# A chain of four residual layers on one core: one stream of a mixing step goes from VectorE to ScalarE and TensorE, the last level search takes in the update behind it, and the gate products of the last layer stand one piece earlier

## The chip, the core and the metric

The kernel runs on one core of a Trainium2 chip. Its engines work side by side and meet through semaphores: TensorE (PE) multiplies matrices into eight PSUM banks, VectorE (DVE), ScalarE (ACT) and GpSimd (POOL) work on vectors, SyncE (SP) and POOL issue most of the DMAs. The metric is the device time of one execution in microseconds (us); less is better.

## The reference

The input x is 8 sequences of 128 tokens with 512 features (1024 rows of 512). Four layers run one after another, each of them x = x + ffn(cond(x)):

```python
# layer 1: four streams of 128 features are mixed by a matrix H of 4 x 4 for each token
H_res = sinkhorn_log(H_res_logits)                  # 50 rounds of row and column sums
H_res = (1.0 - g) * I + g * H_res
x_mixed = jnp.einsum('btij,btjc->btic', H_res, x_streams)
y_distributed = jnp.einsum('btc,btn->btnc', y, H_post)
return (x_mixed + y_distributed).reshape(B, T, nC)
...
# layer 2: a linear layer with two routed low-rank parts (8 experts), of a folded weight
result = jnp.einsum('bsi,oi->bso', x, W) + b
scores = jnp.einsum('bsed,bsed->bse', q, k) / math.sqrt(DK)
combined = jnp.einsum('bse,bser,eor->bso', w, h, Bm) * SCALING
...
# layer 3, cond: each value picks one of 8 quantisers by its size
gi = jnp.sum(jnp.abs(x)[..., None] <= thresholds, axis=-1)
x_quant = jnp.clip(jnp.round(x / d) + zp, 0, N_LEVELS - 1)
x_dequant = (x_quant - zp) * d
# layer 3, ffn: the best of 8 experts, a low-rank product
route_weight = jax.nn.one_hot(topk_idx[..., 0], E) * topk_v
out = jnp.einsum('bser,eor->bso', route_weight[..., None] * h, Bw)
```

## The kernel before, in words

Tokens are split into two groups of 512 (g = 0, 1), each of four tiles of 128 tokens (t). Features are split into four pieces of 128 (c); `X[:, c, toks[g]]` is one piece of one group, 128 x 512 in float32. `X3`, the input of layer 3, lies in the memory of `c1`, the streams of layer 1. Every engine has one program written out by hand, and nothing reorders it: an instruction that waits for a semaphore holds back all that stands behind it on its engine.

The part of the program that the change touches begins near its 194th microsecond, when VectorE has closed the last Sinkhorn chain (`close_chain(1)`).

**Mixing.** Stream i of a group is y times its factor (already in `mixed`) plus four products of a stream j and a column of H. For group 0, VectorE makes streams 0 and 1 (`NS_DVE[0]` = 2). For streams 2 and 3 ScalarE makes the four products (`products1`, line 812, into `part`), and TensorE adds them in PSUM by multiplying `mixed` and the four parts with the identity, which turns the tile as well (`product`, line 385, called in `update1`). For group 1 VectorE makes all four streams (`mix_stream`, line 1168, 64 instructions), and TensorE only turns the tiles (line 543). VectorE then adds the four banks to `X` (`update`, line 1030), which lets TensorE start the gate products of layer 2 (`gate2`).

**Layer 2.** `route2` (lines 1204 to 1215) picks two experts on VectorE, TensorE turns the result (`turn`, line 410), ScalarE copies it out (`turned`, line 699), TensorE goes on with `qk2` and `update2` (lines 565 to 599), VectorE scores (`score2`) and weighs (`attend2`). VectorE adds the outcome into `X3` (`update2`, line 1245).

**Layer 3, group 0: a search through the levels.** For each piece the four calls `quantise(0, c)` run over 8 levels. ScalarE and POOL make the level's values (lines 834, 368, 372), VectorE clamps them (`clamp`, line 1253), ScalarE writes a mask into bank 4 or 5 (line 841), and VectorE copies the level over where the mask says so (`pick`, line 1261). A last step writes the piece of `c3` (line 1274).

**Layer 3, group 1: a search through the sizes.** ScalarE writes the sizes |X3| of group 1 (line 868, into `w2_base`). TensorE spreads piece 0 over all partitions (line 644, into the banks `SPREAD_BANK`); pieces 1 to 3 are spread by 24 DMAs of SP and 24 of POOL (line 321 and 378, 8 of each for a piece). For each piece VectorE (`above3`, line 1289) and ScalarE (two instructions, lines 885 and 889) compare 4 quarters with 2 columns of thresholds, which of them by the tables `ABOVE_DVE` and `ABOVE_ACT`. TensorE turns the answers into three tables by small products (`choose3`, line 618: INV, LO and STEP), and `code3` makes c3 on VectorE in four steps (lines 1295, 1299, 1302, 1305) with a rounding on ScalarE between the first two (`round3`, line 894).

**Layer 3, the end.** `gate3` (line 606) multiplies c3 with the gate weights, four products for a piece; after the last piece `route3` (lines 1312 to 1319 and 1215) picks an expert, `turn` and `turned` turn it, `update3` (line 624) makes the four pieces of a group, VectorE adds them (line 1363), and SP stores them.

## Time and profile before

| | |
|---|---|
| median of three runs | 320.11 us (317.5 to 320.42) |
| the profiled execution | 317.89 us |
| its span, first to last instruction | 316.2 us |
| around the span | 1.69 us |
| busy in the span | PE 276.9, DVE 258.4, ACT 116.5, POOL 53.1 us |
| mean granted clock of TensorE | 0.946 of full speed |

The profiled execution lies near the fastest of the runs. Times of the trace are counted from the start of its span. The granted clock has two levels, 1.00 (2.4 GHz) and 0.50 (1.2 GHz); a mean between them is a stretch with some of both.

### The profile page before, as it was taken

Reading aid. Unit: us, or ns where it says so; the run is one execution under the profiler, and the core shown is the slowest. Engines: PE = TensorE matmul, PEld = TensorE weight load, DVE = VectorE, ACT = ScalarE, POOL = GpSimd, SP = SyncE. Lnnn points to the kernel's source line nnn. Section 1 sums busy time; section 2 is a strip of 40 time slices with the busy share of each in tenths; the row PEclk is TensorE's granted clock in tenths of the full one; section 3 lists DMA queues with packets and bytes.
Section 4 is the critical chain, followed back from the end, with each engine's and each line's share of the span. In section 5 each row is a group of like instructions: output and inputs, shape, how many; then the busy total and the mean of one; then the engine's idle time right before and its main releaser. Section 6 shows DMA issues by size and latency. Waiting matters only on the chain. (4 is left out here: it accounts for less than half of the span.)

```text
span 316.2 us, 4551 instructions
## 1 busy us (share of the span) xinstructions
PE 276.9 (88%) x1328; PEld 157.6 (50%) x1328; DVE 258.4 (82%) x1177; ACT 116.5 (37%) x271; POOL 53.1 (17%) x91
## 2 busy tenths in 40 slices
PE   0899999999949999949799999959999997697895
PEld 0443444545636575529775644438474442453461
DVE  0258800899999999999978889999999999878656
ACT  1012303354417643229101000007376886655500
POOL 8200000000000000000000000008354664680000
PEclk9999969999986999996989999996999997999999
DMA  5931690000000000000000000000000000472006
GB/s 162 274 116 22 218 394 4 2 1 1 1 2 1 0 1 2 1 0 0 0 3 0 0 3 1 0 0 0 0 2 1 1 0 0 114 229 61 3 0 265
DMA packets 8121, 14.92 MB, mean 47 GB/s; under 512 B 3240, under 2 KB 3384, under 8 KB 7712
## 3 DMA queue, kind: packets, MB, share of 16 engines
q1 hardware_dynamic: 6480, 11.84, 10.9%
q0 software_dynamic: 1328, 2.78, 3.3%
q8 instruction: 10, 0.16, 0.2%
q14 instruction: 15, 0.12, 0.1%
q10 hardware_dynamic: 288, 0.01, 0.0%
HBM read 9.38 MB, written 2.10 MB: 36 GB/s over the span
## 5 line engine op out<-in xcount | busy, mean ns | idle before, releaser
L368 POOL TENSOR_SCALAR w_base<-c,d_inv 128x512 f32<-128x512 f32 x4 | 3.2, 812 | 203.9 <-DVE c L1245 203.9
L1140 DVE TENSOR_REDUCE sk_s<-Pm 128x16 f32<-128x64 f32 x161 | 33.4, 235 | 1.1
L1144 DVE RECIPROCAL sk_r<-sk_s 128x16 f32<-128x16 f32 x160 | 33.1, 235 | 1.1
L489 PE MATMUL bank<-w_ffn,w_base 128*128 128x512 f32 (+1 forms) x96 | 34.0, 507 | 0.0
L452 PE MATMUL bank<-w,X 128*128 128x512 f32 x64 | 32.5, 637 | 0.0
L1148 DVE TENSOR_TENSOR Pm<-Pm,sk_r 128x64 f32<-128x64 f32 x160 | 30.7, 219 | 1.2
L594 PE MATMUL bank<-X,fold_base 128*128 128x512 f32 x64 | 28.8, 592 | 0.0
L565 PE MATMUL bank<-fold_base,X 128*128 128x512 f32 x64 | 28.4, 592 | 0.0
L1030 DVE TENSOR_TENSOR X<-bank,X 128x512 f32<-128x512 f32 x16 | 10.5, 686 | 19.8 <-PE bank L385 19.7
L489 PEld LDWEIGHTS bank<-w_ffn,w_base 128*128 128x128 f32 x96 | 16.2, 198 | 14.7 <-issue 14.7
L841 ACT ACTIVATE bank<-l,thr_up 128x512 f32<-128x512 f32 x28 | 18.9, 682 | 6.1 <-DVE l L1261 6.0
L618 PE MATMUL bank<-above,chooser 128*32 128x512 bf16 x288 | 17.0, 380 | 4.3 <-ACT above L889 3.4
L594 PEld LDWEIGHTS bank<-X,fold_base 128*128 128x128 f32 x64 | 12.2, 190 | 15.3 <-issue 15.3
L452 PEld LDWEIGHTS bank<-w,X 128*128 128x128 f32 x64 | 11.8, 203 | 14.2 <-issue 14.2
L565 PEld LDWEIGHTS bank<-fold_base,X 128*128 128x128 f32 x64 | 11.9, 190 | 13.4 <-issue 13.4
L385 PE MATMUL bank<-ident,l 128*128 128x128 f32 x128 | 17.7, 294 | 0.0
L1168 DVE SCALAR_TENSOR_TENSOR mixed<-c,H,mixed 128x128 f32<-128x128 f32 x64 | 16.9, 347 | 0.0
L385 PEld LDWEIGHTS bank<-ident,l 128*128 128x128 f32 x128 | 16.8, 210 | 0.0
L395 PE MATMUL bank<-X,w_down 128*128 128x512 f32 x16 | 9.1, 719 | 7.4 <-DMA X<-in_x 7.4
L385 PE MATMUL bank<-w_gate,X 128*128 128x136 f32 x64 | 12.2, 374 | 3.7 <-issue 1.9
L372 POOL TENSOR_SCALAR w_base<-w_base,delta 128x512 f32<-128x512 f32 x16 | 12.7, 805 | 15.6 <-ACT w_base L834 15.2
L385 PEld LDWEIGHTS bank<-w_gate,X 128*128 128x128 f32 x64 | 11.8, 278 | 4.1 <-issue 4.1
(221 smaller groups left out, 515.4 us busy)
## 6 DMA issues: line engine op xcount, KB each, us to landing
w_ffn<-in_w_ffn SPq DMA_DIRECT2D x1, 2304.0 KB, 10.2
out_x<-c SPq DMA_DIRECT2D x8, 256.0 KB, 2.1
X<-in_x SPq DMA_DIRECT2D x4, 256.0 KB, 6.5
X<-in_x SPq DMA_DIRECT2D x1, 1024.0 KB, 10.5
w<-in_w POOLq DMA_DIRECT2D x1, 1024.0 KB, 9.1
w_base<-in_w_base SPq DMA_DIRECT2D x1, 1024.0 KB, 4.9
mixed<-w_base SPq DMA_DIRECT2D x16, 64.0 KB, 2.7
mixed<-w_base POOLq DMA_DIRECT2D x16, 64.0 KB, 2.4
```

Of the source, the lines that this page charges most:

```text
L372: pool.tensor_scalar(level[v], level[v], -ROUND, delta[:, v:v + 1], ALU.add, ALU.mult).then_inc(pooled_done, 1)
L385: last = pe.matmul(dst, lhsT, rhs, start=(i == 0), stop=(i == len(pairs) - 1))
L452: pe.matmul(bank[4 + b % 2][:], X[:, c, b * P:(b + 1) * P], w1[:, c, :], start=(c == 0), stop=False)
L489: last = pe.matmul(bank[fold_bank(k)][:, 0:n1 - n0], lhs, w2_ffn[:, c, n0:n1], start=(c == 0), stop=(c == C - 1))
L565: pe.matmul(bank[t % 2][:], X[:, c, tile_of(g, t)], fold_base[:, c, F:F + QK], start=(c == 0), stop=False)
L594: pe.matmul(bank[c][:], fold_base[:, i, c * P:(c + 1) * P], X[:, i, toks[g]], start=(i == 0), stop=False)
L618: last = pe.matmul(bank[CHOICE_BANK[k]][32 * j:32 * (j + 1), :], chooser[:, 3 * s + k, h, :], above[:, c % 2, h, j, :], start=(h == 0 and ...
L841: act.activation(bank[4 + j % 2][:], ax[:, n % 2, :], ACT.Relu, scale=-1.0, bias=thr_up[:, u - 1:u]).then_inc(m3_done, 1)
L1140: dve.tensor_reduce(sk_s[:, g], src, X_AXIS, ALU.add).then_inc(sk_step[g], 1)
L1144: dve.reciprocal(sk_r[:, g], sk_s[:, g]).then_inc(sk_step[g], 1)
L1148: dve.tensor_tensor(Pm[:, g], Pm[:, g], sk_r[:, g].unsqueeze(2 if by_col else 3).broadcast_to([P, T, NS, NS]), ALU.mult).then_inc(sk_step[ ...
L1168: dve.scalar_tensor_tensor(out=mixed[:, g, t, i, :], in0=c1[:, g * T + t, j, :], scalar=H[:, g, t, i * NS + j:i * NS + j + 1], in1=mixed[: ...
```

## The change

Group 1's last stream (i = 3) is made like the late streams of group 0: ScalarE writes 16 products into `late_part`, in the memory where c3 of group 1 will stand, and TensorE adds them to `mixed` with 20 products. VectorE is left with 48 instructions of mixing. VectorE then adds layer 2 of group 0 first, clamps three levels, and adds layer 1 of group 1 behind that; the first mask of ScalarE waits for this last addition, because it stands in bank 4 or 5.

The additions `update2(1, 0)` and `update2(1, 1)` stand inside `quantise(0, 3)`. ScalarE makes sizes 0 and 1 (now into `X`, group 0's tokens) before and behind its last mask, and sizes 2 and 3 behind its compares of piece 0. The spread goes into banks 7, 6, 0 and 1 and no longer waits for the last pick; of the eight compares of piece 0, VectorE has four and ScalarE four (before: six and two).

`gate3` puts two tiles into one bank, so that `route3` copies and multiplies two at a time. Of group 1, the gate products of pieces 0 and 1 stand one piece earlier, and those of pieces 2 and 3 stand together behind the loop. In group 0's last update, piece 0 is last.

VectorE around the mixing of group 1, before (`c` of line 1245 is X3, `l` and `w_base` are levels):

```order
L1154 SCALAR_TENSOR_TENSOR H<-Pm,g_mix,eye_rest 128x64
L1168 SCALAR_TENSOR_TENSOR mixed<-c,H,mixed 128x128 x64
L1030 TENSOR_TENSOR X<-bank,X 128x512 x4
L1245 SCALAR_TENSOR_TENSOR c<-bank,b,X 128x512 x4
L1253 TENSOR_SCALAR l<-w_base,ends 128x512
L1253 TENSOR_SCALAR w_base<-w_base,ends 128x512 x2
L1261 COPY_PREDICATED l<-bank,w_base 128x512
L1253 TENSOR_SCALAR w_base<-w_base,ends 128x512
L1261 COPY_PREDICATED l<-bank,w_base 128x512
L1253 TENSOR_SCALAR l<-l,ends 128x512
L1261 COPY_PREDICATED l<-bank,w_base 128x512
L1204 TENSOR_TENSOR lg<-bank,lang_bias 128x16 x2
```

and after:

```order
L1167 SCALAR_TENSOR_TENSOR H<-Pm,g_mix,eye_rest 128x64
L1181 SCALAR_TENSOR_TENSOR mixed<-c,H,mixed 128x128 x48
L1259 SCALAR_TENSOR_TENSOR c<-bank,b,X 128x512 x4
L1265 TENSOR_SCALAR l<-w_base,ends 128x512
L1265 TENSOR_SCALAR w_base<-w_base,ends 128x512 x2
L1043 TENSOR_TENSOR X<-bank,X 128x512 x4
L1275 COPY_PREDICATED l<-bank,w_base 128x512
L1265 TENSOR_SCALAR w_base<-w_base,ends 128x512
L1275 COPY_PREDICATED l<-bank,w_base 128x512
L1265 TENSOR_SCALAR l<-l,ends 128x512
L1275 COPY_PREDICATED l<-bank,w_base 128x512
L1217 TENSOR_TENSOR lg<-bank,lang_bias 128x16 x2
```

The 64 instructions of mixing are 48, the addition into X3 stands ahead of the clamps and the one into X behind them.

ScalarE from the turned copy in the last search to the first rounding, before (line 841 is the mask, line 868 the sizes):

```order
L699 ACTIVATE hid2T<-bank 128x512
L834 ACTIVATE l<-c,d_inv 128x512
L841 ACTIVATE bank<-l,thr_up 128x512
L834 ACTIVATE l<-c,d_inv 128x512
L841 ACTIVATE bank<-l,thr_up 128x512 x3
L868 ACTIVATE w_base<-c 128x512 x4
L885 ACTIVATE sq<-bank,thr_col 128x512 x2
L889 ACTIVATE above<-sq 128x512 x2
L894 ACTIVATE w_ffn<-w_ffn 128x512
```

and after (lines 847 and 875):

```order
L838 ACTIVATE l<-c,d_inv 128x512
L847 ACTIVATE bank<-l,thr_up 128x512 x2
L875 ACTIVATE X<-c 128x512
L847 ACTIVATE bank<-l,thr_up 128x512
L875 ACTIVATE X<-c 128x512
L896 ACTIVATE sq<-bank,thr_col 128x512 x2
L900 ACTIVATE above<-sq 128x512
L896 ACTIVATE w_down<-bank,thr_col 128x512
L900 ACTIVATE above<-sq 128x512
L896 ACTIVATE w_down<-bank,thr_col 128x512
L900 ACTIVATE above<-w_down 128x512 x2
L875 ACTIVATE X<-c 128x512 x2
L905 ACTIVATE w_ffn<-w_ffn 128x512
```

Size 0 stands ahead of the last mask, size 1 right behind it, sizes 2 and 3 behind four compares in place of two.

TensorE from the second piece's choice to the end, before (line 606 is `gate3`, line 618 `choose3`, line 624 `update3`):

```order
L618 MATMUL bank<-above,chooser 32x512 x48
L410 MATMUL bank<-ident,hid 128x128 x4
L618 MATMUL bank<-above,chooser 32x512 x120
L606 MATMUL bank<-w_gate,w_ffn 128x136 x4
L618 MATMUL bank<-above,chooser 32x512 x48
L606 MATMUL bank<-w_gate,w_ffn 128x136 x8
L624 MATMUL bank<-hidT,w_out 128x512
L606 MATMUL bank<-w_gate,w_ffn 128x136 x4
L624 MATMUL bank<-hidT,w_out 128x512 x3
L410 MATMUL bank<-ident,hid 128x128 x4
L624 MATMUL bank<-hidT,w_out 128x512 x4
```

and after (lines 610, 622 and 628):

```order
L622 MATMUL bank<-above,chooser 32x512 x48
L414 MATMUL bank<-ident,hid 128x128 x4
L622 MATMUL bank<-above,chooser 32x512 x24
L610 MATMUL bank<-w_gate,w_ffn 128x136 x4
L622 MATMUL bank<-above,chooser 32x512 x72
L610 MATMUL bank<-w_gate,w_ffn 128x136 x4
L622 MATMUL bank<-above,chooser 32x512 x72
L610 MATMUL bank<-w_gate,w_ffn 128x136 x8
L628 MATMUL bank<-hidT,w_out 128x512 x3
L414 MATMUL bank<-ident,hid 128x128 x4
L628 MATMUL bank<-hidT,w_out 128x512 x5
```

Two of group 1's four gate steps (x4 each) stand inside the choices, the other two directly ahead of the updates; before, one stood inside, and the last one behind an update.

The diff, cut to its core:

```diff
-NS_DVE = (2, NS)
+NS_DVE = (2, 3)
+PARTS = sum(NS - n for n in NS_DVE) * NS * T
...
+        late_part = w2_ffn[:].rearrange("p c n -> p (c n)")[:, C * W:2 * C * W].rearrange("p (t j q) -> p t j q", t=T, j=NS)
...
-        size = w2_base[:]
+        size = X[:, :, 0:W]
...
+        UPD3_ORDER = ((1, 2, 3, 0), (0, 1, 2, 3))
+        GATE3_BANKS = (2, 3)
...
-        SPREAD_BANK = (4, 5, 7, 0)
-        ABOVE_DVE = (((0, 0), (1, 0), (3, 0), (0, 1), (1, 1), (3, 1)),) + (((0, 0), (1, 0), (2, 0), (0, 1), (1, 1)),) * 3
-        ABOVE_ACT = (((2, 0), (2, 1)),) + (((3, 0), (3, 1), (2, 1)),) * 3
+        SPREAD_BANK = (7, 6, 0, 1)
+        ABOVE_DVE = (((2, 0), (3, 0), (2, 1), (3, 1)),) + (((0, 0), (1, 0), (2, 0), (0, 1), (1, 1)),) * 3
+        ABOVE_ACT = (((0, 0), (1, 0), (0, 1), (1, 1)),) + (((3, 0), (3, 1), (2, 1)),) * 3
...
-                            pe.wait_ge(part_done, (m * T + t + 1) * NS)
-                            last = product(dst, [(mixed[:, g, t, i, :], ident[:])] + [(part[m][:, t, j, :], ident[:]) for j in range(NS)])
+                            pe.wait_ge(part_done, ((g * (NS - NS_DVE[0]) + m) * T + t + 1) * NS)
+                            last = product(dst, [(mixed[:, g, t, i, :], ident[:])] + [((late_part if g else part[m])[:, t, j, :], ident[:]) for j in range(NS)])
...
-                    last = pe.matmul(bank[GATE3_BANKS[t]][:, 0:n], c3[:, g, c, t * P:(t + 1) * P], w3_gate[:, c, :],
-                                     start=(c == 0), stop=(c == C - 1))
+                    last = pe.matmul(bank[GATE3_BANKS[t // 2]][:, t % 2 * n:(t % 2 + 1) * n], c3[:, g, c, t * P:(t + 1) * P], w3_gate[:, c, :],
+                                     start=(c == 0 and t % 2 == 0), stop=(c == C - 1 and t % 2 == 1))
...
-                    pe.wait_ge(above_dve, above_by(ABOVE_DVE, c, h if c else 1))
-                    pe.wait_ge(above_act, above_by(ABOVE_ACT, c, h if c else 1))
+                    pe.wait_ge(above_dve, above_by(ABOVE_DVE, c, h))
+                    pe.wait_ge(above_act, above_by(ABOVE_ACT, c, h))
...
             pe.wait_ge(chooser_done, 1)
-            pe.wait_ge(cp_done, C * (LV - 1))
             pe.wait_ge(size_done, 1)
             for j in range(4):
+                if j == 3:
+                    pe.wait_ge(upd_done[2], C + 2)
                 pe.matmul(bank[SPREAD_BANK[j]][:], spread_id[:, j, :], size[:, 0, :], start=True, stop=True).then_inc(spread_mm, 1)
             pe.wait_ge(upd_done[2], G * C)
             pe.wait_ge(w3_in, 32)
             gate3(0, 0)
             gate3(0, 1)
+            pe.wait_ge(cp_done, C * (LV - 1))
             choose3(0, INV)
...
             for c in range(1, C):
                 pe.wait_ge(code_step, 3 * (c - 1) + 1)
+                if c > 1:
+                    gate3(1, c - 2)
                 choose3(c, INV)
-                if c == C - 1:
-                    gate3(1, 0)
                 pe.wait_ge(code_step, 3 * (c - 1) + 3)
                 choose3(c, LO)
                 if c == 1:
                     turn(3, 0, 128)
...
-            gate3(1, 1)
             gate3(1, 2)
+            gate3(1, 3)
             pe.wait_ge(hidT_done[3], 1)
-            update3(0, 0)
-            gate3(1, 3)
-            pe.wait_ge(code_step, 3 * C)
-            for c in range(1, C):
+            for c in UPD3_ORDER[0][:C - 1]:
                 update3(0, c)
             turn(3, 1, 128)
+            update3(0, UPD3_ORDER[0][C - 1])
             pe.wait_ge(hidT_done[3], 2)
-            for c in range(C):
-                if c == C - 1:
-                    pe.wait_ge(out_dve, 1)
+            for c in UPD3_ORDER[1]:
+                if UPD3_BANKS[1][c] == UPD3_BANKS[0][0]:
+                    pe.wait_ge(out_dve, C)
                 update3(1, c)
...
-                            act.activation(part[i - NS_DVE[g]][:, t, j, :], c1[:, g * T + t, j, :], ACT.Copy,
+                            dst = late_part if g else part[i - NS_DVE[g]]
+                            act.activation(dst[:, t, j, :], c1[:, g * T + t, j, :], ACT.Copy,
...
+                        if j == 0:
+                            act.wait_ge(upd_done[1], G * C)
...
             exp(ex[:, 0], lg_s[:, 0], scale=DK ** -0.5)
+            products1(1)
             turned(2, 0, hid2T, 128)
...
-            quantise(0, 3, range(6, LV + LAG))
-
-            act.wait_ge(cp_done, C * (LV - 1))
-            for c in range(C):
+            quantise(0, 3, range(6, LV + LAG - 1))
...
+            size3(0)
+            quantise(0, 3, range(LV + LAG - 1, LV + LAG))
+            size3(1)
...
             above3(0)
+            size3(2)
+            size3(3)
...
                 dve.wait_ge(mix_step[1], MIX[1])
+                dve.wait_ge(part_done, PARTS)
...
-                ps = [bank[k][:, 0:E2 + 128].unsqueeze(1) for k in GATE3_BANKS]
-                for t in range(T):
-                    step(dve.tensor_copy(lg[:, g, t, :], ps[t][:, 0, 0:E2]))
+                ps = [bank[k][:, 0:2 * (E2 + 128)].rearrange("p (t n) -> p t n", t=2) for k in GATE3_BANKS]
+                for h in range(2):
+                    step(dve.tensor_copy(lg[:, g, 2 * h:2 * h + 2, :], ps[h][:, :, 0:E2]))
...
-            for i in range(NS):
+            for i in range(NS_DVE[1]):
                 mix_stream(i)
-            update(1, 1, UPD1_BANKS[1], order=UPD1_ORDER[1])
             for c in range(C):
                 update2(0, c)
-            quantise(0, 0, end=5)
+            for v in range(3):
+                clamp(0, v)
+            update(1, 1, UPD1_BANKS[1], order=UPD1_ORDER[1])
+            quantise(0, 0, end=5, clamps=3)
             route2(1)
...
-            quantise(0, 3)
-            for c in range(C):
-                update2(1, c)
+            quantise(0, 3, end=6)
+            update2(1, 0)
+            quantise(0, 3, first=6, end=7)
+            update2(1, 1)
+            quantise(0, 3, first=7)
+            update2(1, 2)
+            update2(1, 3)
```

## Rows read from the trace of the kernel before

**Rows 1.** Windows: stretch, length; busy (instructions) of PE, PEld, DVE, ACT, POOL; clock; DMA.

```profile
194.00:272.00 78.00, 68.06 (x220) 36.77 (x219) 75.97 (x173) 40.56 (x69) 32.23 (x41) 0.93 0.00 1
...
213.00:219.00 6.00, 5.12 (x22) 5.15 (x23) 6.00 (x10) 4.32 (x7) 4.31 (x6) 0.50 0.00 0
...
264.00:267.00 3.00, 3.00 (x4) 1.01 (x3) 3.00 (x7) 2.54 (x5) 1.11 (x2) 0.50 0.00 0
```

**Rows 2.** Timeline of DVE, mixing to the first search: start, length, line, operation, count.

```profile
194.46 16.89 DVE L1168 SCALAR_TENSOR_TENSOR mixed<-c,H,mixed 128x128 f32<-128x128 f32 x64
...
213.66 2.71 DVE L1245 SCALAR_TENSOR_TENSOR c<-bank,b,X 128x512 f32<-128x512 f32 x4
...
218.60 0.73 DVE L1261 COPY_PREDICATED l<-bank,w_base 128x512 f32<-128x512 uint32 x1
...
221.81 0.23 DVE L1204 TENSOR_TENSOR lg<-bank,lang_bias 128x16 f32<-128x16 f32 x2
...
229.52 1.61 DVE L1261 COPY_PREDICATED l<-bank,l 128x512 f32<-128x512 uint32 x2
```

**Rows 3.** Timeline of ACT, in two windows; in brackets idle time before and its releaser.

```profile
141.56 9.46 ACT L812 ACTIVATE l<-c,H 128x128 f32<-128x128 f32 x32 [3.08 <-DVE H L1154]
...
203.34 0.60 ACT L699 ACTIVATE hid2T<-bank 128x512 f32<-128x512 f32 x1 [15.59 <-PE bank L410]
...
227.77 0.60 ACT L699 ACTIVATE hidT<-bank 128x512 f32<-128x512 f32 x1 [4.76 <-PE bank L410]
228.26 0.69 ACT L841 ACTIVATE bank<-l,thr_up 128x512 f32<-128x512 f32 x1
```

**Rows 4.** Timeline of PE, in two windows.

```profile
153.25 1.06 PE L385 MATMUL bank<-ident,l 128*128 128x128 f32 x8
...
207.53 1.47 PE L543 MATMUL bank<-ident,mixed 128*128 128x128 f32 x12
...
213.88 6.54 PE L385 MATMUL bank<-w_gate,X 128*128 128x136 f32 x32 [1.83 <-DVE X L1030]
...
263.07 5.40 PE L599 MATMUL bank<-hid2T,w_out 128*128 128x512 f32 x8 [2.02 <-ACT hid2T L699]
```

**Rows 5.** Timeline of all engines, from the last search to the first code.

```profile
269.19 2.72 DVE L1245 SCALAR_TENSOR_TENSOR c<-bank,b,X 128x512 f32<-128x512 f32 x4
...
270.80 3.67 PE L644 MATMUL bank<-w_base,spread_id 128*128 128x512 f32 x8 [2.33 <-ACT w_base L868]
...
273.71 1.26 ACT L885 ACTIVATE sq<-bank,thr_col 128x512 bf16<-128x512 f32 x2 [1.14 <-PE bank L644]
...
274.51 2.72 DVE L1289 TENSOR_SCALAR above<-bank,thr_col 128x512 bf16<-128x512 f32 x4 [0.97 <-PE bank L644]
...
278.82 0.69 DVE L1295 TENSOR_TENSOR w_ffn<-c,bank 128x512 f32<-128x512 f32 x1 [1.58 <-PE bank L618]
```

**Rows 6.** The copies of the sizes, by line: issue min/median/max in ns, first and last start.

```profile
L321 SPq DMA_DIRECT2D mixed<-w_base x16: 590/593/1282, 271.3 to 281.6; - x16
L321 SPq DMA_DIRECT2D l<-w_base x8: 588/595/1472, 282.2 to 287.6; - x8
...
DMA to landing us min/median/max: 2.1/2.7/3.4
...
L378 POOL DMA_DIRECT2D l<-w_base x8: 496/497/753, 279.4 to 283.2; - x8
```

**Rows 7.** Timeline of all engines, the last layer's end.

```profile
286.01 0.68 DVE L1295 TENSOR_TENSOR w_ffn<-c,bank 128x512 f32<-128x512 f32 x1
...
297.43 1.19 PE L606 MATMUL bank<-w_gate,w_ffn 128*128 128x136 f32 x8
...
300.15 0.69 DVE L1299 SCALAR_TENSOR_TENSOR w_ffn<-w_ffn,bank 128x512 f32<-128x512 f32 x1 [1.92 <-PE bank L618]
...
301.25 2.12 PE L606 MATMUL bank<-w_gate,w_ffn 128*128 128x136 f32 x16
...
305.20 0.38 DVE L1312 COPY lg<-bank 128x8 f32<-128x8 f32 x4 [2.91 <-PE bank L606]
```

More of the change, by code:

```diff
@@ L323, in _ @@
             for g in range(G):
-                for c in range(C):
-                    sp.wait_ge(out_dve, g * C + c + 1)
+                for k, c in enumerate(UPD3_ORDER[g]):
+                    sp.wait_ge(out_dve, g * C + k + 1)
                     sp.dma_start(out[:, c, toks[g]], X3[:, c, toks[g]]).then_inc(stored, 16)
@@ L803, in _, with products1 @@
                 fold2(k)
-            def products1():
-                g = 0
+            def products1(g):
                 act.wait_ge(H_done, g + 1)
@@ L840, in quantise @@
                         act.wait_ge(ax_done, n + 1)
+                        if j == 0:
+                            act.wait_ge(upd_done[1], G * C)
                         act.activation(bank[4 + j % 2][:], ax[:, n % 2, :], ACT.Relu, scale=-1.0, bias=thr_up[:, u - 1:u]).then_inc(m3_done, 1)
-            products1()
+            products1(0)
             exp(ex[:, 0], lg_s[:, 0])
@@ L1244, in update2, with clamp, quantise @@
                 dve.wait_ge(mix_step[1], MIX[1])
+                dve.wait_ge(part_done, PARTS)
                 dve.scalar_tensor_tensor(out=X3[:, c, toks[g]], in0=bank[c][:], scalar=b2[:, c:c + 1], in1=X[:, c, toks[g]],
                                          op0=ALU.add, op1=ALU.add).then_inc(upd_done[2], 1)
-            def quantise(g, c, first=0, end=LV + 1):
-                def clamp(n, v):
-                    dst = level[v] if v else acc[:, n % 2, :]
-                    dve.wait_ge(pooled_done, n * LV + v + 1)
-                    dve.tensor_scalar(dst, level[v], ends[:, 0, v:v + 1], ends[:, 1, v:v + 1], ALU.max, ALU.min).then_inc(clamped, 1)
+            def clamp(n, v):
+                dst = level[v] if v else acc[:, n % 2, :]
+                dve.wait_ge(pooled_done, n * LV + v + 1)
+                dve.tensor_scalar(dst, level[v], ends[:, 0, v:v + 1], ends[:, 1, v:v + 1], ALU.max, ALU.min).then_inc(clamped, 1)
+            def quantise(g, c, first=0, end=LV + 1, clamps=0):
                 def pick(n, v):
@@ L1264, in quantise @@
                 for v in range(first, end):
-                    if v < LV:
+                    if clamps <= v < LV:
                         clamp(n, v)
@@ L1350, in _ @@
             quantise(0, 2)
-            quantise(0, 3)
-            for c in range(C):
-                update2(1, c)
+            quantise(0, 3, end=6)
[5 more added lines that the diff above has]
+            update2(1, 3)
             above3(0, 0, len(ABOVE_DVE[0]))
@@ L1360, in _ @@
             for g in range(G):
-                for c in range(C):
-                    dve.wait_ge(upd_mm[3], g * C + c + 1)
+                for k, c in enumerate(UPD3_ORDER[g]):
+                    dve.wait_ge(upd_mm[3], g * C + k + 1)
                     dve.tensor_tensor(X3[:, c, toks[g]], bank[UPD3_BANKS[g][c]][:], X3[:, c, toks[g]], ALU.add).then_inc(out_dve, 1)
```

2 lines of the change are left out of this document (1 added, 1 removed).

## The prediction

> **What bounds the kernel now.** I read the engines' shares first, then the windows of the part that the change touches, then the timelines of VectorE, ScalarE and TensorE there, and last the waits behind each row. From 194 us to 272 us VectorE is busy for 75.97 of 78 us [rows 1]; all other engines have room. So in this stretch VectorE's order sets the time, and TensorE stands close behind it. The reader should also see the clock: from 213 to 219 and from 264 to 267 it is 0.50 [rows 1], each time after TensorE had waited: for VectorE's additions into X, and 2.02 us for ScalarE's copy [rows 4]. Behind 272 us no engine is full; there a chain through VectorE, ScalarE and TensorE sets the time, with waits of 0.97, 1.58, 1.92 and 2.91 us on VectorE [rows 5, 7].
>
> A sum over the whole kernel would mislead: what VectorE no longer does is 16 of 64 instructions, 16.89 / 64 = 0.264 us each, 4.2 us [rows 2], but how much of it arrives depends on who is late next. So I follow the new order by the clock of the trace and note, at each meeting of engines, by how much it comes earlier.
>
> **Part 1: mixing and the first search.** VectorE's mixing ends at 194.46 + 48 x 0.264 = 207.1. ScalarE's 16 products cost 9.46 / 32 = 0.30 each, 4.7 us; it was idle for 15.59 us until 203.34 [rows 3], H is there at 194.4, so they are over near 199.2 and cost nothing. If that cover were gone, all of layer 2's addition would wait for them, since it overwrites the streams. The wait on the parts added to this addition is therefore met.
>
> TensorE gets 20 products more. Four of them took 1.06 us [rows 4], so 20 take 5.3 at most; they can begin at 207.53, where the turns stood, and 12 turns (1.47) follow: over by 214.3 at the latest.
>
> VectorE goes on with the addition into X3 and three clamps. Before, from the start of that addition to the first pick were 218.60 - 213.66 = 4.94 us [rows 2], POOL's and ScalarE's making of the levels included; the same work now ends at 212.0. Then come the four additions into X. They took from the mixing's end, 211.35, to 213.66, so 2.4 us [rows 2]: over at 214.4, with TensorE's last bank ready in time or up to 0.5 us late. I take 214.5. The first mask now waits for that; it takes 0.69 [rows 3], so the first pick starts at 215.2, 3.4 us earlier than before. From there to the routing took 221.81 - 218.60 = 3.2 [rows 2]: VectorE is at the routing at 218.4.
>
> Now TensorE decides. Its gate products of layer 2 start at 214.5, a little later than before (213.88). They took 6.54 us at half clock [rows 1, 4]. TensorE now waits about 0.2 to 1 us in place of 2.40 and 1.83, so I take the full clock, at which 16 products of the same shape took 2.12 us [rows 7]: 32 take 4.2, over at 218.7. VectorE waits 0.3 there. From the end of these products (220.42) to ScalarE's copy of the turned result (227.77) were 7.35 us [rows 3, 4], all TensorE's own work: now 226.05. ScalarE's sixth mask stands 0.49 behind that copy and takes 0.69 [rows 3]: 227.2. The sixth pick was at 229.52 [rows 2] with no wait; VectorE itself would be there at 218.7 + (229.52 - 221.81) = 226.4 and waits 0.8 for the mask. So of 3.4 us won, **2.3 us** pass on. Behind that, VectorE, ScalarE and POOL keep their order up to the last search, and TensorE is 227.77 - 226.05 = 1.7 earlier, so the 2.3 should hold.
>
> **Part 2: the last search, the sizes, the first choice.** The two additions inside the search cost VectorE nothing by themselves: the same four stand in its order. The first comes about 4 us ahead of where all four stood (two clamps, three picks and a step lie behind it), near 269.19 - 2.3 - 4 = 262.9 [rows 5]. TensorE's products for it started at 263.07, when ScalarE's copy, in the tempo of the search, let it [rows 4]; now near 260.8, and a quarter of 5.40 even at half clock is 1.35: ready at 262.2. No wait, with 0.7 to spare. The second is met in the same way.
>
> VectorE is done with the additions at 269.19 + 2.72 - 2.3 = 269.6 [rows 5], then four compares (2.72 us for four, the same row kind) to 272.3. The spread no longer comes behind this: size 0 is there near 264.3, TensorE free near 264.5 (266.2 at half clock), and 3.67 us [rows 5] end between 268.2 and 269.9. ScalarE's eight instructions for four compares, two of which took 1.26 [rows 5], need about 4.9 us from 266.5: 271.4, under VectorE's 272.3. The gate products of group 0's pieces 0 and 1 lie between 269.6 and 271.8. From the last compare (277.23) to the first code step (278.82) were 1.6 us for both halves of the choice [rows 5]; the first half can now go ahead, so 0.8: the code step starts at 273.1, 5.7 us earlier. **3.4 us** of that are new: the spread and two compares have left the path.
>
> **Part 3: the copies and the first route.** The copies of piece 1 start when size 1 is made, near 266.1. SP issues them every (281.6 - 271.3) / 15 = 0.69 us, and one lands 2.7 after its issue [rows 6]: 266.1 + 8 x 0.69 + 2.7 = 274.3. VectorE wants them at 273.8, so it waits 0.5. Pieces 2 and 3 are made behind ScalarE's compares, near 272, and land near 280 and 286, ahead of their use (281 and 287) by about 1 us. `route3` has two copies and two products fewer; I take 0.3 us off. TensorE's second pair of gate products ends with it. Piece 1's code starts at 286.01 - 5.7 + 0.5 - 0.3 (I keep 0.1 for the pair) = 280.6: 5.4 earlier, so this part gives back **0.3**.
>
> **Part 4: the end.** The pieces follow one another at ScalarE's pace, which the change leaves alone. The gate step that stood behind the last INV choice (1.19 us, [rows 7]) is the reason of VectorE's wait of 1.92; with it gone, 1.1 come out. Behind the last choice stood two gate steps (2.12), an update and a gate step until 305.20, where VectorE had waited 2.91 [rows 7]; the update and one gate step leave, 305.20 - (301.25 + 2.12) = 1.8 us, but VectorE's last code step ends at 301.2 and the last gate step must follow it, which leaves 1.7. The route's 0.3 comes again; three updates of group 0 now lie ahead of the turn and one between turn and copy, which costs 0.3 where they were hidden before. **2.8 us.** Two gate steps now stand ahead of the INV choices of pieces 2 and 3; I cost them at nothing, as TensorE waits there for ScalarE's compares. Without that cover each is 1.06.
>
> **The sum:** 2.3 + 3.4 - 0.3 + 2.8 = 8.2 us. The profiled execution's 317.89 gives 309.7. The four times shown lie in two pairs (317.5 and 317.89, 320.11 and 320.42); nothing shown says which of them a later execution meets, so I put the sum against their mean, 319.0: **310.8 us**.
>
> **The rivals.** (A) The half clock stays under the gate products of layer 2: TensorE still waits a little ahead of them, and the two stretches at 0.50 show that it can follow a wait of about 2 us [rows 1, 4]. Then they end at 214.5 + 6.5 = 221.0, the sixth pick is where it was, and part 1 gives nothing; the other parts hold: 5.9 us, 313.1. Against it: TensorE works from 207.5 to 214 now.
>
> (B) The earlier gate steps are not covered: two steps of 1.06 push the INV choices of pieces 2 and 3, and through them the code steps: 8.2 - 2.1 = 6.1, 312.9. For it: TensorE's choices wait for the last compare by a margin that no row here measures in the new order.
>
> (C) The change does not do what it says: VectorE, at the first addition inside the search, waits for TensorE and holds the picks behind it, and the masks behind those, so that the sizes come no earlier. Then only part 4 is left: 2.8 us, 316.2, which is within 1%. For it, the margin of 0.7; against it, a late TensorE costs only the difference.
>
> (D) Slower: the copies of piece 1 now hold the whole last part, since they already come 0.5 late. Each us more per issue of SP costs 8. The slowest issues took 1.28 and 1.47 us [rows 6]; eight of 1.47 land 6.2 us later, which leaves a gain of 2. From 2.15 us per issue on, the kernel is slower by over 1%; at twice the slowest, 2.94, it takes 310.8 + 18 = 329. POOL's eight took 0.50 to 0.75 while VectorE compared out of SBUF [rows 6], so I see no sign of it. The Trainium skill, in "SBUF — State Buffer", section "SBUF: two separate sides", says that a DMA issued by GpSimd is kept waiting while VectorE holds the port that both share, and gives 620 ns alone against about 3100 ns beside such an operation. By that figure, as an estimate, the copies of POOL would be late by some 19 us and the time near 329; the trace, with 0.75 as its worst, does not agree.
>
> **How the numbers follow.** Forecast 0.62, A 0.15, B 0.12, C 0.07, D 0.04. A difference under 1% is about what a measurement of this kernel cannot tell from none. Forecast, A and B are faster (0.89), C is the same (0.07), D is slower (0.04). The range goes from 307.5 (the lower pair of runs, and 2 us for covers that I did not count) to 314.3 (A or B at the upper pair), and leaves C, D and the edges out.
>
> **What the changed profile would show.** Part 1: 48 instructions of mixing, the first pick near 215.2, the gate products of layer 2 in some 4.2 us at clock 1.00, the sixth pick near 227.2. Part 2: the spread over before VectorE's last two additions, the first code step near 273.1 with a short wait. Part 3: at most 0.5 us of wait for the copies. Part 4: no wait of 1.92 in the last piece, and 297 in place of 305.20 for the last route. I am wrong if the clock is 0.50 at the gate products, if VectorE waits over 1 us at its first addition inside the search, or if the compares wait for copies.

## The result, and the profile after

| | before | changed |
|---|---|---|
| median, runs | 318.81 us, 4 (317.49 to 320.42) | 308.12 us, 4 (306.23 to 310.23) |
| profiled execution, its span | 317.89, 316.2 us | 308.18, 306.4 us |
| busy PE, DVE, ACT, POOL | 276.9, 258.4, 116.5, 53.1 us | 273.8, 252.4, 122.9, 53.0 us |
| mean granted clock | 0.946 | 0.972 |

The ratio is 0.971, with a 95% interval of 0.9667 to 0.9753. Some executions of a kernel fall into a slower state; the medians here and below include them and the ratios leave them out, so a ratio is not the quotient of two medians. The forecast was 310.8 us in a range of 307.5 to 314.3.

The windows of the changed part after, with the columns of [rows 1] (seventh value the clock):

```profile
193.50:269.00 75.50, 69.69 (x261) 38.42 (x259) 71.80 (x155) 48.02 (x90) 34.88 (x47) 1.00 0.02 6
213.00:219.00 6.00, 5.11 (x36) 4.43 (x37) 4.74 (x12) 5.13 (x9) 2.05 (x3) 1.00 0.01 3
264.00:267.00 3.00, 3.00 (x8) 1.29 (x8) 2.83 (x6) 2.81 (x5) 1.25 (x3) 1.00 0.10 24
```

Both stretches that stood at 0.50 in [rows 1] are at 1.00, and VectorE is busy for 71.80 of 75.50 us where it was for 75.97 of 78.

VectorE from the mixing to the sixth pick, which answers to [rows 2]; start, length, row, and in brackets the wait ahead:

```profile
193.52 12.69 DVE L1181 SCALAR_TENSOR_TENSOR mixed<-c,H,mixed 128x128 f32<-128x128 f32 x48
...
211.26 2.48 DVE L1043 TENSOR_TENSOR X<-bank,X 128x512 f32<-128x512 f32 x4
214.56 0.74 DVE L1275 COPY_PREDICATED l<-bank,w_base 128x512 f32<-128x512 uint32 x1 [0.82 <-ACT bank L847]
...
217.87 0.26 DVE L1217 TENSOR_TENSOR lg<-bank,lang_bias 128x16 f32<-128x16 f32 x2 [0.37 <-PE bank L389]
...
226.38 1.60 DVE L1275 COPY_PREDICATED l<-bank,l 128x512 f32<-128x512 uint32 x2 [0.54 <-ACT bank L847]
```

Mixing is 4.20 us shorter, and three waits of 0.37 to 0.82 us take part of that. ScalarE and TensorE in the same place, for [rows 3, 4]:

```profile
193.51 4.78 ACT L816 ACTIVATE w_ffn<-c,H 128x128 f32<-128x128 f32 x16 [6.70 <-DVE H L1167]
...
225.17 0.60 ACT L703 ACTIVATE hidT<-bank 128x512 f32<-128x512 f32 x1 [6.20 <-PE bank L414]
```

```profile
211.06 1.47 PE L547 MATMUL bank<-ident,mixed 128*128 128x128 f32 x12
213.89 3.94 PE L389 MATMUL bank<-w_gate,X 128*128 128x136 f32 x32 [1.36 <-DVE X L1043]
```

The products of ScalarE lie beside VectorE's mixing, and the gate products of layer 2 take 3.94 us in place of 6.54.

All engines from the last search to the first code, for [rows 5]:

```profile
262.34 0.73 DVE L1259 SCALAR_TENSOR_TENSOR c<-bank,b,X 128x512 f32<-128x512 f32 x1
263.88 3.67 PE L649 MATMUL bank<-X,spread_id 128*128 128x512 f32 x8
...
267.45 1.40 DVE L1259 SCALAR_TENSOR_TENSOR c<-bank,b,X 128x512 f32<-128x512 f32 x2
268.77 2.72 DVE L1303 TENSOR_SCALAR above<-bank,thr_col 128x512 bf16<-128x512 f32 x4
268.91 2.12 PE L610 MATMUL bank<-w_gate,w_ffn 128*128 128x136 f32 x16 [1.36 <-DVE c L1259]
270.96 4.07 PE L622 MATMUL bank<-above,chooser 128*32 128x512 bf16 x72
272.49 0.69 DVE L1309 TENSOR_TENSOR w_ffn<-c,bank 128x512 f32<-128x512 f32 x1 [1.00 <-PE bank L622]
```

The additions inside the search wait for nothing, and the spread follows TensorE's work for layer 2 with no wait of its own (2.33 us before); it ends as VectorE starts its last two additions. The copies, for [rows 6] (ns of one issue, first and last start), and the end, for [rows 7]:

```profile
L325 SPq DMA_DIRECT2D mixed<-X x16: 588/594/1371, 265.5 to 275.9; - x16
...
DMA to landing us min/median/max: 2.0/2.6/4.0
```

```profile
279.43 0.68 DVE L1309 TENSOR_TENSOR w_ffn<-c,bank 128x512 f32<-128x512 f32 x1
...
284.31 3.42 PE L622 MATMUL bank<-above,chooser 128*32 128x512 bf16 x60 [0.64 <-ACT above L900]
...
290.08 3.42 PE L622 MATMUL bank<-above,chooser 128*32 128x512 bf16 x60 [0.47 <-ACT above L900]
...
292.34 0.69 DVE L1313 SCALAR_TENSOR_TENSOR w_ffn<-w_ffn,bank 128x512 f32<-128x512 f32 x1 [0.70 <-ACT w_ffn L905]
...
295.76 0.26 DVE L1326 COPY lg<-bank 128x16 f32<-128x16 f32 x2 [1.29 <-PE bank L610]
...
303.29 0.69 DVE L1383 TENSOR_TENSOR c<-bank,c 128x512 f32<-128x512 f32 x1 [0.17 <-PE bank L628]
```

VectorE waits for no copy in this part, and the wait of 1.92 in the last piece is one of 0.70 for ScalarE.

All traces can be laid over each other at the start of group 1's mixing, ahead of which the program is the same. This start itself lies at 194.46 us before and at 193.52 after, 0.94 us sooner with nothing changed ahead of it. The table counts from there, in us, for one profiled execution of each kernel. Its columns are the start of the sixth pick, the end of layer 2's last addition, the starts of the first code steps of pieces 0 and 1, the start of group 1's route, and the end of the kernel's last addition:

| kernel | sixth pick | last addition of layer 2 over | first code step | second | last route | end of the last addition |
|---|---|---|---|---|---|---|
| before | 35.06 | 77.45 | 84.36 | 91.55 | 110.74 | 119.22 |
| changed | 32.86 | 75.33 | 78.97 | 85.91 | 102.24 | 110.46 |
| mixing alone | 32.87 | 75.39 | 84.00 | 91.19 | 110.38 | 118.85 |
| mixing, four products | 32.86 | 75.42 | 82.33 | 89.53 | 108.72 | 117.19 |
| late part alone | 35.06 | 77.38 | 81.02 | 87.96 | 107.14 | 115.36 |
| end alone | 35.06 | 77.52 | 85.98 | 92.91 | 109.25 | 117.47 |

So between these two executions 8.76 us come from the changed part, and with the 0.94 they make 9.7 of the 9.8 us between the spans. The medians lie 10.7 us apart.

### The profile page after: what moved, and what is told of

The parts are those of the page before. It is cut to its first block and busy times, and to the rows that moved or that the text cites. A ratio compares the mean times of both kernels' runs of the same rounds, so it can differ in the third digit from the quotient of the medians.

```text
span 306.4 us, 4618 instructions
## 1 busy us (share of the span) xinstructions
PE 273.8 (89%) x1364; PEld 156.8 (51%) x1364; DVE 252.4 (82%) x1151; ACT 122.9 (40%) x291; POOL 53.0 (17%) x91
## 5 line engine op out<-in xcount | busy, mean ns | idle before, releaser
L456 PE MATMUL bank<-w,X 128*128 128x512 f32 x64 | 31.8, 626 | 0.0
L376 POOL TENSOR_SCALAR l<-l,delta 128x512 f32<-128x512 f32 x16 | 12.2, 768 | 7.1 <-ACT l L838 6.7
L389 PE MATMUL bank<-w_gate,X 128*128 128x136 f32 x64 | 9.4, 313 | 3.8 <-issue 2.4
L1181 DVE SCALAR_TENSOR_TENSOR mixed<-c,H,mixed 128x128 f32<-128x128 f32 x48 | 12.7, 346 | 0.0
```

The lines of the kernel that those rows point to most:

```text
L376: pool.tensor_scalar(level[v], level[v], -ROUND, delta[:, v:v + 1], ALU.add, ALU.mult).then_inc(pooled_done, 1)
L389: last = pe.matmul(dst, lhsT, rhs, start=(i == 0), stop=(i == len(pairs) - 1))
L456: pe.matmul(bank[4 + b % 2][:], X[:, c, b * P:(b + 1) * P], w1[:, c, :], start=(c == 0), stop=False)
```

## Experiments: the parts alone

Theory: the change is a sum of three parts. Rival: they only pay together, or one of them does it all. Each kernel here is the kernel before with one part; their medians stand beside 318.65 us of before on the same chip.

**The mixing alone** (new order of VectorE's additions included):

```diff
-NS_DVE = (2, NS)
+NS_DVE = (2, 3)
...
+            products1(1)
             turned(2, 0, hid2T, 128)
...
```

> The kernel before with the mixing part alone: stream 3 on ScalarE and TensorE, layer 2's addition and three clamps ahead of the addition into X. My theory, order: the first pick comes 24.1 us after the start of the mixing in place of 24.14 - 3.1 = 21.0, and the copy of the turned result on ScalarE decides the sixth pick, so 2.1 us are won up to layer 2's last addition and the whole is 2.1 us faster (0.7%). Rival, saved work: all 16 instructions count, 4.2 us. Rival, clock: what counts is that TensorE's gate products of layer 2 run at clock 1.00, 2.6 us.

Measured: 316.98 us, ratio 0.997 (0.9928 to 1.0011). Of 2.06 us won up to the last addition of layer 2, as expected, 0.37 are left at the end, where 2.1 were expected. TensorE's spread, and the windows around it:

```profile
267.78 5.37 PE L647 MATMUL bank<-w_base,spread_id 128*128 128x512 f32 x8 [4.02 <-ACT w_base L874]
```

```profile
268.00:270.00 2.00, 2.00 (x4) 0.86 (x4) 1.64 (x3) 1.50 (x3) 1.47 (x3) 0.64 0.29 67
270.00:272.00 2.00, 2.00 (x3) 0.70 (x3) 0.75 (x1) 0.00 (x0) 2.00 (x5) 0.51 0.68 174
```

TensorE was done with layer 2 sooner, waited 4.02 us in place of 2.33, and its spread took 5.37 us at 0.51 to 0.64 in place of 3.67. The difference, 1.70, is what went.

**The late part alone** (update inside the search, sizes, spread banks, compares, two tiles to a gate bank):

```diff
...
-            quantise(0, 3)
-            for c in range(C):
-                update2(1, c)
+            quantise(0, 3, end=6)
+            update2(1, 0)
+            quantise(0, 3, first=6, end=7)
+            update2(1, 1)
...
```

> The kernel before with the late-update part alone (the additions and sizes inside the last search, the spread in other banks, four compares each), and the gate banks packed two tiles to a bank, which the spread's new banks need. My theory: the parts add up; from layer 2's last addition to the first code step 3.3 us are won, and about 0.3 in each of the two routes: 3.9 us in all (1.2%). Rival, overlap: without the mixing part TensorE's products for the addition inside the search come late, VectorE waits for them with the picks behind it, and under 2.5 us are won.

Measured: 312.6 us, ratio 0.9805 (0.9743 to 0.9868). In the table 3.86 us are won, 3.27 of them between the last addition of layer 2 and the first code step: both as expected, and the rival falls. The ratio says more: 1.95%, and the forecast 1.2% lies just outside its interval.

**The end alone** (order of `gate3` and `update3`, two tiles to a gate bank):

```diff
...
+                if c > 1:
+                    gate3(1, c - 2)
                 choose3(c, INV)
-                if c == C - 1:
-                    gate3(1, 0)
...
```

> The kernel before with the tail part alone: gate banks packed, group 1's gate products one piece earlier, the new order of the last updates. My theory: VectorE's wait of 1.92 us in the last piece falls to 0.7, the last route comes another 1.7 us earlier, and each route is 0.3 shorter: 3.4 us (1.1%). Rival: the earlier gate products delay the choices of pieces 2 and 3 by up to 1.06 us each, and 1.3 us are won.

Measured: 315.3 us, ratio 0.9885 (0.9834 to 0.9936). From the first code step to the end there are 31.49 us in place of 34.86: 3.37, as expected. But the first code step is 1.62 late, at a place that this edit does not touch, so the end is only 1.75 sooner in the table:

```profile
271.51 5.22 PE L645 MATMUL bank<-w_base,spread_id 128*128 128x512 f32 x8 [2.33 <-ACT w_base L867]
```

The wait ahead of it is the same 2.33 us as in [rows 5], where the spread then took 3.67.

**TensorE busy ahead of the spread.** The mixing alone, with products that nobody reads in TensorE's gap; the same work is computed. First seven, then four:

```diff
...
             update2(1)
+            for _ in range(4):
+                pe.matmul(bank[6][:], fold_up[:, 0:P], hidT[:, 0, :], start=True, stop=True)
             pe.wait_ge(hid_done[2], G)
...
```

> The mixing part alone (as the run that has it alone), with seven products more on TensorE (128 x 512, into bank 6, read by nobody) in its gap of 4.02 us ahead of the spread. Nothing is left out. My theory: what was won ahead was lost there to the half clock: the spread took 5.37 us in place of 3.67. With TensorE at work it takes 3.67 and the last addition ends about 117.1 us after the start of mixing (118.85 without the products, 119.22 in the kernel before), 2.1 us won. Rival: the clock is not what costs there (the sizes or the compares are), and the end stays within 0.5 us of 118.85.

> The mixing part alone, with four products more on TensorE ahead of the spread in place of seven: seven took 6.17 us (263.65 to 269.65), more than the gap of 4.02 us, and the spread began 1.9 us late, so that run could not tell. Four take 3.5 us and are over near 267.2, before the sizes are there. My theory (the half clock ate what the mixing won): the spread takes 3.67 at clock 1.00 from 267.8, the first code step is 2.1 us earlier after the start of mixing than in the kernel before (82.3 against 84.36), the end near 117.1. Rival: the clock is not what costs, the end stays near 118.9.

Measured: with seven 315.6 us beside 318.98, ratio 0.9863 (0.9811 to 0.9916), the end at 118.91; with four 314.85 beside 319.53, ratio 0.9897 (0.9833 to 0.9961), the end at 117.19. TensorE with seven, and with four (two records for each product):

```profile
263.65 6.17 PE L643 MATMUL bank<-hidT,fold_up 128*128 128x512 f32 x14
...
269.65 3.60 PE L649 MATMUL bank<-w_base,spread_id 128*128 128x512 f32 x8
```

```profile
265.28 3.60 PE L643 MATMUL bank<-hidT,fold_up 128*128 128x512 f32 x8
269.47 3.67 PE L649 MATMUL bank<-w_base,spread_id 128*128 128x512 f32 x8 [0.59 <-ACT w_base L876]
```

With seven the spread began 1.82 us later than in the mixing alone and took 1.77 less, so the late start gave back what the clock won, and the trace told nothing apart. By its ratio this kernel is faster than the mixing alone all the same, and its profiled execution does not show where. With four the forecast held to 0.1 us: 2.03 us reach the end. So between these executions it was the clock that ate the mixing's gain.

Now the parts add up: 2.03 for the mixing and 3.86 for the late part, both with the spread at full clock, and 3.37 for the end, counted from behind the spread. The last two both hold the packed gate banks (0.25 and 0.26, at the two routes), so 9.26 - 0.51 = 8.75, against 8.76 in the whole. In the full change the spread follows TensorE's own work and takes 3.67 us, which is why the mixing pays there without idle products.

This sum holds for the executions in the table. The ratios show a larger gain than the table, or a smaller loss, in every run here and below, by 0.4 to 4 us (an estimate: the ratio's distance from 1 times 317.5 us). The end alone shows one way to such a difference: with the same work and the same wait ahead of it, its spread took 1.55 us longer than in the execution of before that stands in the table. An execution of before like that would make every gain in the table larger by as much; how often it meets either clock is not shown.

## Experiments: one piece at a time

**The clock at the gate products of layer 2.** The kernel before, with two and two idle products in TensorE's two gaps ahead of them:

```diff
...
+                if g:
+                    pe.wait_ge(upd_done[1], g * C + 1)
+                    for _ in range(2):
+                        pe.matmul(bank[7][:], fold_up[:, 0:P], hidT[:, 0, :], start=True, stop=True)
                 pe.wait_ge(upd_done[1], (g + 1) * C)
...
```

> The kernel before, with four products more on TensorE (128 x 512, into banks that are overwritten later) in the two gaps ahead of the gate products of layer 2: 1.83 and 2.40 us of waiting in before. Nothing of the computation is left out. My theory: the clock there is a matter of TensorE's waiting, so the gate products take about 3.9 us in place of 6.54, as in the changed kernel; but VectorE's own queue decides when the routing begins (27.35 us after the mixing starts) and the last addition ends 119.2 us after it, so the device time is that of before, within 1%. Rival: the full clock under the gate products is itself what part 1 won, 2.1 to 2.6 us, and VectorE's shorter mixing only came along with it: then the sixth pick is at about 32.9 after the start of mixing and the time 0.7% shorter.

Measured: 320.19 us beside 318.98, ratio 1.009 (1.0041 to 1.0139): slower. TensorE at three places:

```profile
213.02 3.88 PE L385 MATMUL bank<-w_gate,X 128*128 128x136 f32 x32
...
226.19 0.66 PE L410 MATMUL bank<-ident,hid 128*128 128x128 f32 x4 [2.42 <-DVE hid L1222]
227.53 3.50 PE L577 MATMUL bank<-fold_up,hidT 128*128 128x512 f32 x4 [0.69 <-ACT hidT L706]
```

```profile
270.80 6.08 PE L651 MATMUL bank<-w_base,spread_id 128*128 128x512 f32 x8 [4.02 <-ACT w_base L875]
```

The gate products have the full clock, and the sixth pick comes at 35.05 all the same (35.06 before): the rival falls, the full clock alone wins nothing there. The converse is not tested: in the changed kernel TensorE decides the sixth pick, so the shorter mixing may well need the full clock (3.94 us in place of 6.54) to pay. The ratio lies within the 1% that I gave, but the end comes at 122.49 and not at 119.2, and the interval leaves 1 out. A TensorE that is done sooner waits longer for VectorE (2.42) and for the sizes (4.02), and what follows runs slow: four products took 3.50 us (1.98 in before), the last addition of layer 2 ends 0.87 late, the spread takes 2.41 us more, 3.27 in all at the end.

**The old order of VectorE's additions,** in the changed kernel:

```diff
+            update(1, 1, UPD1_BANKS[1], order=UPD1_ORDER[1])
             for c in range(C):
                 update2(0, c)
-            for v in range(3):
-                clamp(0, v)
-            update(1, 1, UPD1_BANKS[1], order=UPD1_ORDER[1])
...
```

> The changed kernel, but VectorE adds into X right behind the mixing, as before the change, and then layer 2's addition and the clamps. My theory, order: VectorE stands still for 4.8 us, until TensorE has summed stream 3; the first pick comes 3.9 us later than in the changed kernel and the sixth 3.0 us later; the kernel is 5.8 us faster than before (1.8%) in place of 8.8 (2.8%). Rival, saved work: the 16 instructions are what counts and the order does not matter: 8.8 us, no wait above 1 us.

Measured: 309.73 us beside 318.65, ratio 0.9761 (0.9682 to 0.9839). Its profiled execution reached the mixing at 191.10 us, so the table's count is the fairer one: the end at 114.22, 3.76 later than the changed kernel and 5.0 ahead of before, where 5.8 were expected.

```profile
208.84 2.48 DVE L1043 TENSOR_TENSOR X<-bank,X 128x512 f32<-128x512 f32 x4 [5.05 <-PE bank L389]
...
225.99 3.37 PE L574 MATMUL bank<-fold_up,hidT 128*128 128x512 f32 x4 [0.69 <-ACT hidT L703]
```

VectorE stands for 5.05 us until TensorE has made the stream, and its last addition of layer 2 ends at 79.10, behind the 77.45 of before. Of these 1.65, 0.93 are there at the sixth pick; behind it the products that the keys come from ran slow (3.37 us, as in the run before). Handing the stream over is a loss there; the additions and clamps that now fill the wait make it a gain.

**The copies of piece 1 later,** in the changed kernel:

```diff
-            size3(1)
...
             above3(0)
+            size3(1)
             size3(2)
```

> The changed kernel, with size 1 made behind ScalarE's compares of piece 0 in place of right behind the last mask, so that the 16 copies of piece 1 are issued some 4.3 to 4.9 us later. My theory: the copies had slack, and the part of the delay that exceeds it becomes a wait of about 4 us at the first compare of piece 1; that shifts the second code step, and all behind it, by about 2.8 us: 1% longer than the changed kernel, so a ratio of about 0.98 to before. Rival (D of the prediction): the copies hold the whole last part with no slack, and each us costs one: 4.3 us or more, a ratio near 0.985.

Measured: 313.41 us beside 318.98, ratio 0.9811 (0.9743 to 0.9878). SP's first issue came 4.9 us later, VectorE's compare waited 4.41, and the end was 4.46 later than the changed kernel's. SP's issues and VectorE's compare:

```profile
270.43 10.34 SPq L325 DMA_DIRECT2D mixed<-X  x16
...
277.69 0.88 DVE L1303 TENSOR_SCALAR above<-mixed,thr_col 128x512 bf16<-128x512 f32 x2 [4.41 <-DMA mixed<-X]
```

The ratio fits both accounts (0.98 and 0.985); the trace tells them apart. My 2.8 fell and the rival's price holds: behind some 0.4 us of room each us costs one. VectorE holds the code step's own instructions behind that compare, so nothing takes the wait up.

**The streams first,** in the changed kernel: three additions into X ahead of the clamps, the mask waiting for three.

```diff
-        UPD1_ORDER = [tuple(range(n, NS)) + tuple(range(n)) for n in NS_DVE]
+        UPD1_ORDER = [(2, 3, 0, 1), (0, 1, 2, 3)]
...
-                            act.wait_ge(upd_done[1], G * C)
+                            act.wait_ge(upd_done[1], G * C - 1)
...
```

> The changed kernel, with TensorE turning streams 0 to 2 ahead of adding up stream 3, VectorE adding those three streams ahead of its clamps, the fourth pick ahead of the routing, and ScalarE's sixth and seventh mask ahead of the turned copy. My theory: once TensorE and VectorE are level, the small waits in the changed kernel (0.82 at the first pick, 0.37 at the routing, 0.54 at the sixth pick) are order and not work; they go, the gate products start about 0.7 us earlier, the sixth pick is near 31 in place of 32.86 us after the start of mixing, and the last addition near 108.8 in place of 110.46: 1.7 us. Rival: TensorE's work from the mixing to the turned copy decides, and only its earlier start of 0.7 us passes on.

Measured: 307.95 us beside 318.98, ratio 0.9639 (0.9587 to 0.9691). The sixth pick came at 30.60, 2.26 sooner than in the changed kernel, but the last addition of layer 2 ended at 74.97 and the kernel at 110.10, 0.36 sooner. VectorE behind the pick:

```profile
227.85 0.43 DVE L1242 TENSOR_TENSOR prod<-bank,keys 128x256 f32<-128x256 f32 x1 [0.75 <-ACT keys L824]
...
230.76 1.75 DVE L1265 TENSOR_SCALAR w_base<-w_base,ends 128x512 f32<-128x512 f32 x2 [0.59 <-POOL w_base L376]
```

My theory falls: the waits are only moved. Behind the wait for the keys VectorE is 1.44 us ahead of the changed kernel, behind the wait for a level, which ScalarE begins after the keys, 0.86, and at this search's last picks 0.40. The rival comes nearer the time, but not TensorE alone decides: its gate products started only 0.15 us sooner, and 0.36 reached the end.

**Two more steps from there.** First other banks for the gate products, then the sizes sooner and the keys later:

```diff
-        GATE3_BANKS = (2, 3)
+        GATE3_BANKS = (4, 5)
...
-        CHOICE_BANK = (4, 5, 7)
+        CHOICE_BANK = (2, 3, 7)
...
```

> The run with the streams first, with two edits: the gate products of layer 3 use banks 4 and 5 (free from the last pick on) and the choices 2 and 3, so that the gate products of group 0's pieces 0 and 1 fall into TensorE's 1.36 us of waiting for VectorE's last addition; and the last addition into X stands ahead of the third clamp. My theory: the first choice starts with the compares, and the first code step comes 1.0 us earlier for the bank edit and 0.3 for the other; but the copies of piece 1 land only 0.4 us ahead of their use in the changed kernel (the run with late copies: 7.1 us from SP's first issue to the end of VectorE's wait), so VectorE now waits some 0.5 us for them: the last addition ends near 109.3 us after the start of mixing, against 110.10. Rival 1: the copies have room, 108.8. Rival 2: TensorE is full from the first choice to the first route, the gain goes into a wait at the route, 109.8.

```diff
...
             size3(0)
-            quantise(0, 3, range(LV + LAG - 1, LV + LAG))
             size3(1)
+            quantise(0, 3, range(LV + LAG - 1, LV + LAG))
...
```

> The kernel of the run with other gate banks, with two edits more: VectorE makes pieces 0 and 1 of layer 2's addition one behind the other, and ScalarE size 1 straight behind size 0, ahead of its last mask, so that the copies of piece 1 start about 1 us earlier; and ScalarE makes the first levels of piece 1 of the search ahead of the keys, VectorE its first clamp ahead of the scores. My theory: the wait for the copies goes (0.5 us), and the waits of 0.75 for the keys and 0.59 for a level shrink by about 0.8 together: the last addition ends near 108.2 us after the start of mixing. Rival: the last mask, now behind size 1, comes 0.6 later and holds the last pick and all behind it, so that nothing is won over the run before it (109.3).

Measured: 307.7 and 306.16 us beside 319.53, ratios 0.967 (0.9601 to 0.9738) and 0.9629 (0.9554 to 0.9703); the ends at 109.69 and 109.49. The first of the two, around the first choice:

```profile
268.20 2.02 PE L610 MATMUL bank<-w_gate,w_ffn 128*128 128x136 f32 x16
...
272.37 3.42 PE L622 MATMUL bank<-above,chooser 128*32 128x512 bf16 x60 [0.44 <-DVE above L1303]
273.25 0.69 DVE L1309 TENSOR_TENSOR w_ffn<-c,bank 128x512 f32<-128x512 f32 x1 [0.94 <-PE bank L622]
```

The gate products left the path, as meant, but the code step waits 0.94 us where it waited 1.00: the choice needs the last compare, and the products ahead of it cost 0.06. All three accounts that I gave for this run fall (no wait for a copy, none at the route beyond the changed kernel's 1.29, and not the time that free copies should have given). Of its 0.41 over the run before it, 0.33 are there at the last addition of layer 2 already, so they belong to the other edit, the earlier last addition into X. The second step won 0.20 of 1.1 expected. The last kernel ends 0.97 us sooner than the changed one by the table. Its interval overlaps that of the changed kernel, so the times alone don't show that it is faster.

## Why the prediction was right, and where it was not

**Part 1, forecast 2.3, measured 2.20** at the sixth pick and 2.12 at the last addition of layer 2. The rows stand within 0.4 us of the working: gate products at full clock, ScalarE's mask late by 0.54 (0.8 forecast). TensorE's wait was 1.36, above the 0.2 to 1 that I gave it, and the clock was full nevertheless, as in the eight other traces with 0.88 to 1.36 us of waiting there (3.94 or 3.95 us for the products). What I wrote as "the 2.3 should hold" hung on part 2: with the spread in its old place 0.37 held, and 2.03 only with TensorE kept busy ahead of it.

**Part 2, forecast 3.4, measured 3.27** (5.39 at the first code step, less 2.12). The first addition came without a wait. The spread ended as the last two began (267.55 and 267.45), a little later than "over before". The step of 0.8 us from the last compare to the code step was 1.00, by the run with other banks almost all the choice's own time.

**Part 3, forecast -0.3, measured +0.25.** This is the step that missed: "VectorE wants them at 273.8, so it waits 0.5". VectorE did not wait at all. In the run with late copies, where its compare did wait, 7.26 us passed from SP's first issue to the compare (277.69 less 270.43); here there were 7.62, so the copies came some 0.4 us ahead. I had put 8 x 0.69 + 2.7 = 8.2: the eighth copy follows the first by seven intervals, which makes 7.5. The packed route gave its 0.25, and the 0.1 kept for the pair did not come either.

**Part 4, forecast 2.8, measured 3.12** (8.76 less 5.64 at the second code step). The gate steps ahead of the choices of pieces 2 and 3 are covered: TensorE still waits 0.64 and 0.47 behind them for ScalarE. VectorE's two waits fell by 1.22 (1.1 forecast) and 1.62 (1.7), and from the route to the end 0.26 were won: the 0.3 that I put against the new order of the updates was not paid. From the start of mixing the route came at 102.24, where the forecast 297 is 102.5.

**The sum,** 8.2, came out at 8.76; part 3 missed by 0.55, and the small misses of the others (-0.18, -0.13, +0.32) cancel. The rest of the difference to 309.7 is the earlier start of the mixing, 0.94 us, which no step spoke of and which is chance as far as these runs show. Of the time forecast, 310.8, another 1.1 us is the base: I put the sum against the mean of four times, and the changed kernel's median lies at its own profiled execution.

**The rivals.** A (half clock) is not in the trace: 1.00 under the gate products. B (no cover): the waits of 0.64 and 0.47 speak against it. C: no wait at the first addition. D: the issues of the copies are no slower than before (median 594 ns, 593 before), and some 0.4 us of room was left; but the price per us that D puts is real, as the late copies show. POOL's issues took 0.50 to 0.75 us again beside VectorE's compares. The Trainium skill, in "SBUF — State Buffer", section "SBUF: two separate sides", has about 3100 ns for a DMA issued by GpSimd that overlaps a `tensor_copy` of VectorE; beside these compares, of 0.44 us each, the trace of the changed kernel shows no such wait. Whether they hold the port that the two engines share, no run here shows, so the estimate of 329 us took over a figure from another case.

## What to carry to other kernels

Handing work to an idle engine paid here only with something to fill the first engine's wait: the same stream was a loss at the old place of the additions. TensorE did best with its next product straight behind its last (the spread: 3.67 us, against 5.37 behind a wait of 4.02); sooner done and then idle made the kernel slower, by 0.9%. A part that is tried alone can hide its worth (0.37 of 2.06) when a later stage then meets the half clock, so follow each gain in the trace to the place where it goes. A single execution of the kernel before is a base with a clock of its own, as the spread of 3.67 and 5.22 us shows.

## What the runs showed of the hardware

- In 13 profiled executions of kernels with the same program up to the mixing, its start lay between 191.10 and 195.16 us. The clock granted ahead differs: from 40 to 80 us it was 0.94 before, 0.96 after, 1.00 at the start of 191.10 and 0.80 in the three runs that started latest, at 195.04 to 195.16. Another with 1.00 there started at 193.59, so this stretch alone does not set it, and what does stays open. The spread of 4.1 us is near half of what this change wins.
- The same wait does not always bring the same clock. Behind 2.33 us of waiting the spread took 3.67 us once and 5.22 us in another kernel with the same program ahead; behind 4.02 us it took 5.37 and 6.08.
